# The first attention layer: next chunk's edge logits between this chunk's scan steps

## The edit

The logits of chunk k + 1 are made in chunk k: turn 0 after the first transposes, turns 1 to 3 between the later scan steps, the rest after the last scan; chunk 0's stand before the loop. They use other banks (three for destination rows, two for encodings), and `prod` has two buffers, so that a turn's sum by head follows the next turn's products. The terms of the next chunk are made during the sums, as in the other layers, so each `hot_t` turn is loaded twice.

```diff
-            row_ps = [[sum_ps[0], sum_ps[1]], [spare_ps, weight_ps]]
-            enc_ps = [sum_ps[2], sum_ps[3]]
-            term_ps = [scan_ps, small_ps]
+            row_ps = [sum_ps[0], sum_ps[1], sum_ps[2]]
+            enc_ps = [sum_ps[3], spare_ps]
-            prod = sb("prod", [P, STEP, FEAT])
+            prod = sb("prod", [P, 2, STEP, FEAT])
...
+            def destination_turn(k, t):            # TensorE
+                turn = k * TURNS + t
+                p = t % 2
...
+                for b in range(2):
+                    n = turn * 2 + b
+                    if n >= 2:
+                        pe.wait_ge(enc_out, n - 1)
+                    for j in (2 * b, 2 * b + 1):
+                        mm = pe.matmul(enc_ps[b][...], attr[...], attr_w[:, :], start=True, stop=True)
+                    mm.then_inc(enc_done, 1)
+                    if n >= 3:
+                        pe.wait_ge(enc_used, n - 2)
+                    for j in (2 * b, 2 * b + 1):
+                        mm = pe.matmul(row_ps[n % 3][...], hot_f[...], nt[...], start=True, stop=True)
+                    mm.then_inc(dst_done, 1)
...
             def chunk(k, i, half):                 # TensorE
-                terms_too = not with_attr and not is_last(k)
+                terms_too = not is_last(k)
-                if with_attr:
-                    pe.wait_ge(sum_taken, k * CHUNK + STEP)
-                    destination_rows(k)
                 ...  (transposes of z)
                 mm.then_inc(z_turned, 1)
+                destinations(0)
                 ...  (ends of scan a, its entry column, first)
+                destinations(1)
                 ...  (ends of scan b)
+                destinations(2)
                 ...  (fall, entry column)
+                destinations(3)
                 ...  (transposes of scan b)
                 mm.then_inc(top_turned, 1)
+                destinations(*range(4, TURNS))
+                if with_attr and terms_too:
+                    destinations_taken(k + 1)
+                    windows.load((k + 1) * CHUNK)
...
             def chunk(k, i, half):                 # VectorE
-                    for t in range(TURNS):
-                        edge_logits(k, t)
...
                 v.sem_inc(entry_ready, 1)
+                destinations(0)
...
                 v.sem_inc(ends_ready, 1)
+                destinations(1)
...
                 v.sem_inc(entry_ready, 1)
+                destinations(2)
...
                 v.sem_inc(top_ready, 1)
+                destinations(3)
                 ...  (acc times factor)
+                destinations(4)
                 v.wait_ge(top_turned, k + 1)
                 ...  (z less top)
+                destinations(*range(5, TURNS))
                 v.wait_ge(weights_made, k * 2 + 1)
```

More of the change, by code:

```diff
@@ L1335, in attention_edges @@
     width = ROW + 1 if own_edge else FEAT + heads
-    CHAIN = 25 + (3 if own_edge else 0) + (0 if with_attr else 1)
+    CHAIN = 26 + (3 if own_edge else 0) + (1 if with_attr else 0)
     with ExitStack() as ctx:
@@ L1374, in attention_edges @@
         if with_attr:
-            HALF_TERMS = TURNS // 2 * STEP * 24
-            row_ps = [[sum_ps[0], sum_ps[1]], [spare_ps, weight_ps]]
-            enc_ps = [sum_ps[2], sum_ps[3]]
-            term_ps = [scan_ps, small_ps]
+            row_ps = [sum_ps[0], sum_ps[1], sum_ps[2]]
+            enc_ps = [sum_ps[3], spare_ps]
             hot_f = sb("hot_f", [P, 2, SCAN_LEN])
@@ L1458, in _ @@
             if with_attr:
-                sp.dma_start(prod[0:3, 0, :], d["L1_gnn_edge_W"]).then_inc(weights_in, 16)
-                sp.dma_start(prod[3:4, 0, :], d["L1_gnn_edge_b"].rearrange("(a f) -> a f", a=1)).then_inc(weights_in, 16)
+                sp.dma_start(prod[0:3, 0, 0, :], d["L1_gnn_edge_W"]).then_inc(weights_in, 16)
+                sp.dma_start(prod[3:4, 0, 0, :], d["L1_gnn_edge_b"].rearrange("(a f) -> a f", a=1)).then_inc(weights_in, 16)
             for t in range(RING):
@@ L1463, in _, with turn_of_use, load_use, destinations_used @@
                 load_hot(t, t)
+            def turn_of_use(use):
+                return use // (2 * TURNS) * TURNS + use % TURNS
+            def load_use(use):
+                if use < 2 * CHUNKS * TURNS:
+                    load_turn(turn_of_use(use), use % RING)
+            def destinations_used(k, t):
+                turn = k * TURNS + t
+                sp.wait_ge(hot_f_made, turn + 1)
+                load_use(k * 2 * TURNS + t + RING)
+                sp.wait_ge(enc_done, turn * 2 + 2)
+                if turn + 2 < CHUNKS * TURNS:
+                    load_attr(turn + 2, t % 2)
+            def terms_used(k, t):
+                sp.wait_ge(terms_done, k * TURNS + t + 1)
+                load_use((k * 2 + 1) * TURNS + t + RING)
             if with_attr:
@@ L1469, in _ @@
                     sp.dma_start(attr_w[n * 4:(n + 1) * 4, :], attr_w_part[:, n // 3, :]).then_inc(weights_in, 16)
+                for t in range(TURNS):
+                    destinations_used(0, t)
+                for t in range(TURNS):
+                    terms_used(0, t)
             else:
@@ L1473, in _ @@
                     load_turn(t + RING, t % RING)
[L1475 to L1482, removed]
             def turn_summed(k, t):
@@ L1488, in turn_summed @@
                     load_hot(turn + RING, t % RING)
-                if not with_attr and not is_last(k) and (k < CHUNKS - 2 or t < TURNS - RING):
+                if with_attr:
+                    if not is_last(k):
+                        terms_used(k + 1, t)
+                elif not is_last(k) and (k < CHUNKS - 2 or t < TURNS - RING):
                     load_turn(turn + (TURNS + RING), t % RING)
             def chunk(k, half):
-                if with_attr:
+                if with_attr and not is_last(k):
                     for t in range(TURNS):
-                        destinations_used(k, t)
+                        destinations_used(k + 1, t)
                 if k < CHUNKS - 2:
@@ L1518, in _ @@
             pe.sem_inc(sum_made, AHEAD)
-            pe.sem_inc(dst_done, 4)
             if with_attr:
@@ L1538, in _ @@
             held = [None]
+            use_of_terms = lambda k, t: (k * 2 + 1) * TURNS + t if with_attr else k * TURNS + t
             def first_terms():
@@ L1542, in first_terms @@
                 for t in range(TURNS):
-                    pe.wait_ge(turn_in[t % RING], 16 * (t // RING + 1))
+                    pe.wait_ge(turn_in[t % RING], 16 * (use_of_terms(0, t) // RING + 1))
                     for j, window in enumerate(turn_windows(t, t * STEP)):
@@ L1546, in first_terms @@
                     mm.then_inc(terms_done, 1)
-            def destination_rows(k):
-                for t in range(TURNS):
[L1551 to L1561, removed]
+            def destination_turn(k, t):
+                turn = k * TURNS + t
+                p = t % 2
+                if t == 0:
+                    windows.load(k * CHUNK)
+                of = turn_windows(t, turn * STEP)
+                pe.wait_ge(attr_in[p], (turn // 2 + 1) * 48)
+                pe.wait_ge(hot_f_made, turn + 1)
+                for b in range(2):
[3 more added lines that the diff above has]
+                    for j in (2 * b, 2 * b + 1):
+                        mm = pe.matmul(enc_ps[b][:, j % 2 * FEAT:(j % 2 + 1) * FEAT], attr[:, p, j * P:(j + 1) * P],
+                                       attr_w[:, :], start=True, stop=True)
+                    mm.then_inc(enc_done, 1)
+                    if n >= 3:
+                        pe.wait_ge(enc_used, n - 2)
+                    for j in (2 * b, 2 * b + 1):
+                        mm = pe.matmul(row_ps[n % 3][:, j % 2 * FEAT:(j % 2 + 1) * FEAT], hot_f[:, p, j * P:(j + 1) * P],
@@ L1562, in destination_rows @@
                                        nt[:, bass.ds(of[j], 1), 0:FEAT].rearrange("p a f -> p (a f)"),
                                        start=True, stop=True)
[L1564 to L1572, removed]
@@ L1574, in _, with destinations_taken @@
-            if not with_attr:
-                first_terms()
-            def chunk(k, i, half):
-                terms_too = not with_attr and not is_last(k)
-                if with_attr:
-                    windows.load(k * CHUNK)
-                elif terms_too:
+                    mm.then_inc(dst_done, 1)
+            def destinations_taken(k):
+                pe.wait_ge(enc_used, (k + 1) * TURNS * 2)
+                pe.wait_ge(enc_out, (k + 1) * TURNS * 2)
+            if with_attr:
+                for t in range(TURNS):
+                    destination_turn(0, t)
+                destinations_taken(0)
@@ L1582, in chunk, with destinations @@
+            first_terms()
+            def chunk(k, i, half):
+                terms_too = not is_last(k)
+                def destinations(*turns):
+                    if with_attr and not is_last(k):
+                        for t in turns:
```

(86 more changed lines are left out.)

## The program it belongs to

```python
h = (x @ W.T).reshape(n, H, D)                      # 8 heads of 32
alpha = einsum('ehd,hd->eh', h[src], a_src) + einsum('ehd,hd->eh', h[dst], a_dst)
enc = relu(edge_attr @ edge_W.T + edge_b).reshape(-1, H, D)
alpha = alpha + sum(enc * h[dst], axis=-1)
alpha = where(alpha >= 0, alpha, 0.2 * alpha)
ex = exp(alpha - segment_max(alpha, dst)[dst])
out = segment_sum(h[src] * ex, dst) / segment_sum(ex, dst) + bias
```

## The kernel as it stood

| | |
|---|---|
| median of 3 runs | 4939.08 us (4936.62 to 4951.13) |
| profiled execution: its time, its span | 4948.93 us, 4947.1 us |
| TensorE / VectorE / ScalarE / GpSimd busy | 66% / 70% / 17% / 53% |
| the edge layer, about 1844 to 2735 us | 891 us, VectorE busy 699.35, TensorE 657.09 |
| mean granted TensorE clock | 0.812 |

### Its profile

How to read it: one execution, slowest core, us unless ns; L and a number is a source line. 1 busy time by engine, 2 the same in 40 slices (tenths; PEclk the granted TensorE clock), 3 DMA queues, 4 the chain that set the end, 5 groups by cost and what they waited for, 6 DMA issues and landing times. The chain is left out here.

```text
span 4947.1 us, 60517 instructions
## 1 busy us (share of the span) xinstructions
PE 3286.3 (66%) x12578; PEld 1945.6 (39%) x12578; DVE 3460.2 (70%) x8208; ACT 817.3 (17%) x1737; POOL 2601.9 (53%) x2668
## 2 busy tenths in 40 slices
PE   7999899996666546767676546565366563365662
PEld 2444455554444334444444323333233332233331
DVE  6688766665555548788877757787477787487777
ACT  2222100003566422122221200000100001100000
POOL 4000277776777526535350077773377770477770
PEclk9999999998888767878787768777678786677776
DMA  5322466666666545535352256564466662466662
GB/s 180 141 99 94 139 205 201 202 197 185 197 194 195 155 125 141 145 99 146 104 135 68 73 174 195 174 194 106 135 184 194 178 186 61 136 194 184 187 179 66
DMA packets 417604, 760.53 MB, mean 154 GB/s; under 512 B 81714, under 2 KB 235765, under 8 KB 417177
## 3 DMA queue, kind: packets, MB, share of 16 engines
q0 software_dynamic: 127872, 354.77, 27.2%
q1 hardware_dynamic: 274820, 349.81, 21.5%
q10 hardware_dynamic: 14610, 52.65, 2.6%
HBM read 576.61 MB, written 180.29 MB: 153 GB/s over the span
## 5 line engine op out<-in xcount | busy, mean ns | idle before, releaser
L708 POOL DMA_INDIRECT rows<-dram_nodes,src_idx x1760 | 1690.1, 960 | 1421.2 <-POOLq L1078 544.6
L1631 PE MATMUL att_sum_ps<-rows,att_onehot 128*128 128x265 f32 (+1 forms) x3520 | 1171.7, 459 | 56.3 <-ACT rows L1673 31.6
L1837 DVE TENSOR_TENSOR acc<-acc,att_sum_ps 128x265 f32 (+1 forms) x1760 | 746.3, 424 | 169.9 <-PE att_sum_ps L1631 131.0
L874 POOL DMA_INDIRECT fwd_rows<-dram_rel_table_f,fwd_idx x440 | 433.1, 984 | 596.6 <-ACTq L745 462.9
L1822 DVE TENSOR_TENSOR rows<-rows,att_weight_ps 128x256 f32<-128x256 f32 x1760 | 716.4, 413 | 13.2 <-ACT att_weight_ps L1671 12.4
L1631 PEld LDWEIGHTS att_sum_ps<-rows,att_onehot 128*128 128x128 f32 x3520 | 598.5, 209 | 315.6 <-DVE rows L1822 119.7
L874 POOL DMA_INDIRECT bwd_rows<-dram_rel_table_b,bwd_idx x440 | 418.8, 952 | 147.7 <-issue 126.4
L922 PE MATMUL bwd_sum_ps<-bwd_rows,bwd_onehot 128*128 128x257 f32 x880 | 297.3, 496 | 206.4 <-DMA bwd_rows<-dram_rel_table_b,bwd_idx 196.2
L1526 PE MATMUL att_sum_ps<-att_nt_part,att_hot_t 128*128 x1320 | 238.0, 186 | 249.8 <-DVE rows L1822 122.6
L322 PE MATMUL group_out_ps<-group_w_f,rel_xt 128*128 128x512 f32 x800 | 372.7, 597 | 0.0
L895 PE MATMUL fwd_out_ps<-w_b,rel_xt 128*128 128x512 f32 x800 | 362.9, 597 | 14.1 <-DVE fwd_rows L977 14.1
(11 more groups left out here) (277 smaller groups left out, 4113.4 us busy)
## 6 DMA issues: line engine op xcount, KB each, us to landing
att_onehot<-dram_hot SPq DMA_DIRECT2D x440, 256.0 KB
att_hot_t<-dram_hot_t SPq DMA_DIRECT2D x440, 128.0 KB
dram_rel_table_f<-rel_stage ACTq DMA_DIRECT2D x100, 512.0 KB, 2.6
dram_rel_table_b<-rel_stage SPq DMA_DIRECT2D x100, 512.0 KB
dram_hot<-bwd_hot SPq DMA_DIRECT2D x110, 256.0 KB
rows<-dram_nodes,src_idx POOLq DMA_INDIRECT x1760, 3.1
dram_hot_t<-bwd_hot_t SPq DMA_DIRECT2D x110, 128.0 KB
rel_xt<-in_x_t SPq DMA_DIRECT2D x75, 128.0 KB, 2.2
```

Of the source, the lines that this page charges most:

```text
L708: gp.indirect_dma_start(out=rows[:, k % 2, t * STEP + j, 0:width], out_offset=None, in_=table, in_offset=bass.IndirectOffsetOnAxis(ap=idx[ ...
L874: gp.indirect_dma_start(out=rows[:, at * STEP + j, 0:FEAT], out_offset=None, in_=table, in_offset=bass.IndirectOffsetOnAxis(ap=idx[:, tile ...
L1631: pe.matmul(sum_ps[j][:, 0:width], onehot[:, t % RING, j, :], rows[:, half, t * STEP + j, 0:width], start=True, stop=True).then_inc(sum_ma ...
L1837: v.tensor_tensor(a, a, sum_ps[j][:, 0:width], ALU.add).then_inc(sum_taken, 1)
```

## Timing with the edit

Run time went up by 0.72%.

The changed kernel takes 4976.35 us (median of 4 runs, 4971.05 to 4987.57) against 4940.59 us for the kernel before, also over 4 runs: a ratio of 1.0072, with a 95% interval of 1.0048 to 1.0096. It is slower by about 36 us, where 4885 us was forecast. The profiled execution spans 4977.8 us, 30.7 more than the one before.

A forecast was written before the change was run, and what follows sets the result against it. VectorE bounds the edge layer, with waits on TensorE in logits and scan; 48 us a chunk falls to about 42, saving 60 us over ten chunks, less some 4 us for the first chunk's terms: 4885 us, range 4854 to 4922.

The forecast's parts named there:

- 6 us a chunk less: Edge layer, logits and scan: the change saves about 6 us in each of ten chunks, 60 us.
- The edge layer's path runs through VectorE, with waits on TensorE in both logits and scan, and the change takes waits away: Edge layer after z: 48 us a chunk against 36 us of VectorE work; not all 12 us of waits comes back.
- Two turns at 4.8 us, one at 3.8, seven at 2.6: Ten turns of the next chunk's logits: two slow after TensorE idles, one between, seven at VectorE's 2.6 us of work.
- the sum: Logits and scan of a chunk after the change: turns, 7 us of scan steps and 3 us of tail, about 42 us.
- The 7 us of steps and 3 us of tail: Edge layer chunk: scan steps between the turns take 7 us and the tail 3 us, within about 42 us.
- TensorE's program order makes the first scan's ends wait behind a turn: Scan in the edge layer: TensorE follows program order, so the first scan's ends wait behind a whole turn.
- The first chunk's terms cost some 4 us: Start of the edge layer: the first chunk's terms, a pass of their own, cost some 4 us.
- Gathers are no limit, and the small terms fit under the sums: Edge layer: 40 gathers need 38 us, some 50 with gaps, under 75 a chunk; small terms move under VectorE-limited sums.
- The other side: the clock held down through all ten turns, about 5040 us: Rival: gaps between scan steps keep turns slow, 48 us, some 10 us more a chunk, near 5040 us; slower 0.06.

## Afterwards

### Why the prediction was wrong

The main cause of the measured outcome is ScalarE's program order. The change puts a chunk's two exponentials, which wait for the scan's result, ahead of the encodings of turn 5. TensorE stands still for 1.5 to 2.6 us in each of ten chunks, and turns behind the stall run at the 1.2 GHz level. With the exponentials moved behind all encodings, and nothing else changed, a chunk took 80.6 us in place of 85.3 on average, against 83.06 in the kernel before, and the kernel was 0.9974 of the kernel before (0.9962 to 0.9986), where the change as made is 1.0072. This decides the sign. The forecast had 6 us a chunk less, the change as made took 2.3 more; of these 8.3 us the place of the exponentials is 4.7.

Two more costs made the gain that is left small. The first chunk got 11.8 us longer: its terms, a pass of their own, keep VectorE waiting 8.13 us. And interleaving itself is worth some 2 us a chunk (2.4 by means over the ten chunks, 1.7 by medians), not 6, with its first turns at the 1.2 GHz level.

Point by point:

- *The edge layer's path runs through VectorE, with waits on TensorE in both logits and scan, and the change takes waits away.* The place was right. But part of those waits was the clock and not the order of the work: matmuls whose result nobody reads ("fillers"), put into TensorE's gaps, took the kernel before, unchanged otherwise, from 83.06 to 78.2 us a chunk, ratio 0.99.
- *Two turns at 4.8 us, one at 3.8, seven at 2.6.* This step of the sum failed. In the chunk whose trace is read, the fourth of ten, turns 0 to 3 took 5.05, 5.08, 5.07 and 4.71 us, 3.9 more than forecast for them; turns 6 and 7 took 3.91 and 4.73, 3.4 more than forecast; the four turns at the full clock took 2.8 each, 0.8 more in all. From the first transposes to the first weighing it took 51.2 us, not 42. I had the clock recover in the third turn because it did so in the kernel before, where TensorE works on without a scan step in between. Between the scan steps it did so in five of ten chunks, where turns 0 to 3 took 16.6 to 16.7 us against the 16.0 of the sum; in the other five it stayed at 0.50 for some 24 us, and they took 19.9 to 20.1. The second fall, behind the stall, came in all ten, and the sum had none.
- *The 7 us of steps and 3 us of tail.* The steps took 5.9 us and the tail 3.0. But no term of the sum stood for a wait on ScalarE: the prediction does not name it, 17% busy as it was before, nor the place of its instructions. The stall, 2.62 us in the chunk read, is the missing term, and it also set off the second slow stretch: with the exponentials behind all encodings both are gone in nine of ten chunks.
- *TensorE's program order makes the first scan's ends wait behind a turn.* Right: 4.96 us, against 0.57 before. Where turn 0 ran at the full clock it is still 2.9 to 3.0 us, so this is the part of the order that the clock does not pay back.
- *The first chunk's terms cost some 4 us.* VectorE waits 8.13 us for them: TensorE starts the pass 2.69 us after its last product, pauses 0.8 us between its groups of matmuls for nothing that the profile shows, and at its end waits for loads of `hot_t`. With 3.5 us more in its logits the first chunk is 11.8 us longer.
- *Gathers are no limit, and the small terms fit under the sums.* Nothing in the traces speaks against either: from the first weighing to the last add the sums took 30.7 us in the chunk read after the change, 31.0 before.
- *The other side: the clock held down through all ten turns, about 5040 us.* The loss was of this kind but smaller, since six of ten turns were slow in the chunk read and not all, and the kernel ended at 4976; 0.06 was too small a chance for it.

The Trainium skill, TensorE: Matmul & The Clock Gate, section "HAM oscillation — how this bites in real kernels", tells of a matmul loop whose burst of work is shorter than the wait for data behind it, and which falls to the lower clock again in every pass. The changed kernel's trace agrees that the fall comes back in every pass: the granted clock is 0.50 in the scan of all ten chunks. It adds that a stretch with TensorE nearly always busy, 5.00 of 5.00 us and 6.00 of 6.00, can stay there, as it did in five of the ten.

What stays open: with fillers in both, the changed kernel with the exponentials last is 0.9887 of its reference (0.9861 to 0.9913) and the kernel before 0.99 (0.9873 to 0.9928). The intervals overlap, so the times do not show that interleaving is worth anything there; the 2.0 us a chunk between them (0.9 by medians) rest on one trace each (between chunks whose clock never fell it is 2.8), and a first chunk that is 8.9 us longer (42.4 against 33.5) takes nearly half of the 20 us back. The exponentials' wait also holds some of VectorE's own order: TensorE's transposes of the scan end at 2168.3, and VectorE copies them at 2172.92, behind its work for turns 3 and 4. Moving that copy forward was not run. Nor is it known why the clock recovered between the scan steps in five chunks and not in the other five.

### What to carry to other kernels

When one stage's work is moved between the steps of another, write down the new order of every engine, the idle ones too: an instruction that waits for the last step of the old chain holds up all that was put behind it. Price TensorE's moved work at the clock that the stretch it moves into has been granted, not the one it left. Before a rearrangement that is to fill gaps of TensorE, fill the gaps with matmuls that nobody reads: here that alone gave 1%, and shows what the clock is worth apart from the order. And read a stage in more than one pass of its loop: here the chunk that was read, and the mean over ten, each hid that the passes differ.

### What the runs showed of the hardware

The busy share and the granted clock go apart. In the changed kernel TensorE was busy 22.5 of the 24.5 us from 2142.5 to 2167 and the clock stayed at 0.50; with the same work it rose some 10 us earlier in five of ten chunks. With the ten turns in a row behind the scan it rose after one slow turn, 5 us, in eight of ten chunks. It fell with a delay, too: after the 2.62 us stall the next half turn of row products still took 1.13 us, and the one behind it 2.07. A filler of 20 bf16 matmuls took 4.48 us in a gap of 5.2. Put into that gap of the changed kernel alone, it had the clock at 1.00 through the next turn in nine of ten chunks; with the exponentials moved last as well, in five; mostly it then fell in the turn after, behind gaps of 1.25 and 1.13 us in one chunk read.
